# Four gated cross-attention layers: last layer's first two tiles prepared inside the routed experts, expert tokens weighed four ahead, statistics two tiles ahead

**Profile.** One profiled execution on the slowest core, in us unless ns is written; L12 is line 12 of the kernel. 1 busy time (PEld: TensorE's weight loads), 2 busy tenths in 40 slices (PEclk: granted clock), 3 DMA queues, 4 the chain that ended last, 5 costly groups with the idle time before them and its releaser, 6 DMA issues.

```text
span 506.4 us, 10977 instructions
## 1 busy us (share of the span) xinstructions
PE 473.3 (93%) x3904; PEld 335.0 (66%) x3908; DVE 339.1 (67%) x934; ACT 262.3 (52%) x915; POOL 108.7 (21%) x231
## 2 busy tenths in 40 slices
PE   8999799999999999999798999877999988999986
PEld 4556588888888888877432444775867654666653
DVE  1545778888998888797464442967973545767634
ACT  3444788887877787767200123206865333343531
POOL 1000011112224222310110001934220011145332
PEclk9999999999999999999999999999999999999999
DMA  8900400000000000000644431320000000000000
GB/s 228 330 26 3 166 1 2 2 1 2 2 2 1 2 1 1 2 1 5 206 129 144 147 126 41 110 99 1 3 0 1 2 0 1 3 4 1 3 23 22
DMA packets 12887, 23.35 MB, mean 46 GB/s; under 512 B 2017, under 2 KB 5057, under 8 KB 12449
## 3 DMA queue, kind: packets, MB, share of 16 engines
q1 hardware_dynamic: 12432, 22.33, 13.7%
q10 hardware_dynamic: 400, 0.31, 0.2%
HBM read 22.05 MB, written 0.59 MB: 45 GB/s over the span
## 4 chain that ended last, share of the span: by engine, by line
PE 79%; DVE 9%; issue 4%; POOL 4%; ACT 3%; POOLq 0%; DVEq 0%; ACTq 0%
PE psum L598 13%; PE psum L668 11%; PE psum L648 6%; PE psum L1169 5%; PE psum L1571 3%; PE psum L1172 3%; PE psum L1494 3%; PE psum L669 3%; PE psum L1481 3%; PE psum L286 2%; PE psum L309 2%; PE psum L1663 2%; PE psum L1706 2%; PE psum L323 2%; PE psum L289 2%
## 5 line engine op out<-in xcount | busy, mean ns | idle before, releaser
L623 ACT ACTIVATE E<-psum,nm 128x154 f32<-128x154 f32 x288 | 110.6, 396 | 49.3 <-DVE nm L613 24.7
L598 PE MATMUL psum<-G,xT 128*128 128x308 f32 x256 | 82.4, 428 | 0.0
L668 PE MATMUL psum<-VOM,PT 128*128 128x128 f32 x576 | 76.4, 275 | 0.5 <-DVE X L687 0.4
L668 PEld LDWEIGHTS psum<-VOM,PT 128*128 128x128 f32 x576 | 70.0, 192 | 1.0 <-DVE X L687 1.0
L623 ACT ACTIVATION_READ_ACCUMULATOR E<-psum,nm 128x1 f32 x288 | 60.6, 210 | 0.0
L635 DVE TENSOR_TENSOR NM<-E,rr 128x512 f32<-128x512 f32 x72 | 50.0, 694 | 2.5
L655 ACT ACTIVATE PT<-psum 128x640 f32<-128x640 f32 x72 | 50.6, 703 | 1.6 <-PE psum L649 1.6
L598 PEld LDWEIGHTS psum<-G,xT 128*128 128x128 f32 x256 | 41.8, 191 | 10.4 <-issue 5.8
L648 PE MATMUL psum<-cf_sb,NM 128*128 128x128 f32 x288 | 43.7, 274 | 4.1 <-ACT PT L655 3.2
L648 PEld LDWEIGHTS psum<-cf_sb,NM 128*128 128x128 f32 x288 | 34.0, 140 | 19.2 <-issue 8.9
L217 POOL TENSOR_SCALAR ve<-mv 128x1 f32<-128x1 f32 x40 | 9.1, 228 | 143.9 <-DVE mv L213 143.1
(11 more groups left out here) (274 smaller groups left out, 920.8 us busy)
## 6 DMA issues: line engine op xcount, KB each, us to landing
VOM<-r_rows SPq DMA_DIRECT2D x32, 256.0 KB, 3.4
VOM<-r_rows SPq DMA_DIRECT2D x32, 128.0 KB, 2.9
w_sb<-in_w SPq DMA_DIRECT2D x1, 2056.0 KB, 7.2
w_sb<-in_w SPq DMA_DIRECT2D x1, 1610.0 KB, 12.6
w_sb<-in_w SPq DMA_DIRECT2D x1, 1024.0 KB, 10.3
w_sb<-in_w SPq DMA_DIRECT2D x5, 192.0 KB, 7.0
w_sb<-in_w SPq DMA_DIRECT2D x3, 256.0 KB, 6.4
X<-in_x SPq DMA_DIRECT2D x1, 512.0 KB, 12.1
```

Of the source, the lines that this page charges most:

```text
L598: mm = pe.matmul(dst, lhs, G[l % 2][:, t // TPB, h:h + 2, :], start=True, stop=(l != 1))
L623: a = act.activation(E[:, u % 2, j, 0:KEYS], sview(u)[j // 2][:, (j % 2) * KEYS:(j % 2 + 1) * KEYS], ACT.Exp, bias=nm[:, u % 2, j:j + 1], ...
L668: pe.matmul(o, PT[:, u % 2, j, :], VOM[l % 2][:, t // TPB, 4 * g + j, :], start=(g == 0 and j == 0), stop=False)
```

**Starting point.**

| | us |
|---|---|
| median of 3 runs | 508.96 (508.04 to 509.97) |
| the profiled execution | 508.22, span 506.4 |
| TensorE busy | 473.3 (93%) |
| VectorE busy | 339.1 (67%) |
| ScalarE busy | 262.3 (52%) |
| GpSimd busy | 108.7 (21%) |
| TensorE's share of the chain that ended last | 79% |

**Task.**

```python
for l in range(4):          # ...
    x = x + tanh(g_xattn[l]) * xattn_l(layernorm(x), ctx)
    x = x + tanh(g_ffn[l]) * ffn_l(layernorm(x))
# xattn: softmax(q k^T * scale) v, projected; 16, 16, 4, 16 heads
# ffn 0: x8 = fp8(x); x8 @ fp8(w).T + bias
# ffn 1: rw = gate(x)  (16 experts, softmax of thresholded cosine similarity)
#        q, k, v = sum_e rw[e] * (x @ proj[e])       (64 channels each)
#        a = causal softmax attention; out = sum_e (rw[e] * a) @ o_proj[e]
# ffn 2: 2 shared and 16 routed experts, top 4 by router: sum_e p[e] * (gelu(x @ up[e]) @ down[e])
# ffn 3: r, k = sigmoid, squared relu of shifted mixes of x; out = r * (k @ W_v)
```

**Modification.**

- `dve_f1_weigh` (new) weighs the tokens for one expert. Four are weighed in the last iterations of the attention pipeline, and in the expert loop each pair of experts weighs for the pair after next, behind the gate's steps or the causal attention's step.
- In layer 1's gate the second half and the transposes stand earlier in the order.
- Layer 2's first tiles: the statistics stand two tiles ahead of the normalisation, and GpSimd's part is split likewise. GpSimd's preparation of layer 3's keys and values moves behind the attention of layer 2.
- Layer 3: both of the first two tiles are prepared beside sequence 1's routed experts. The three score products of tile 0 go to bank pairs 0, 4 and 2; the first stands ahead of the last down projection. The fill products of the first two iterations are fewer.

```diff
     def attention(layers, eng, kind, first, last):
...
-                first = layers[0] == 0 and i == 1
-                if not first:
-                    prepare(eng, kind, layers, i)
+                prepare(eng, kind, layers, i)
...
-                if first:
-                    prepare(eng, kind, layers, i)
                 for at, l in enumerate(layers):
                     gate(eng, kind, l, 0, i - at * TILES * per)
+                if layers[0] == 0 and n + 1 <= i <= n + 2:
+                    for r in range(2):
+                        dve_f1_weigh(eng, 2 * (i - n - 1) + r)
-    GATE = {(1, 0): dict(norm=22, logits=24, a=(24, 25, 26), exp=26, b=(28,), turn=31),
-            (1, 1): dict(norm=0, logits=4, a=(4, 5, 6), exp=7, b=(8,), turn=9)}
+    GATE = {(1, 0): dict(norm=22, logits=24, a=(24, 25, 26), exp=26, b=(27,), turn=28),
+            (1, 1): dict(norm=0, logits=4, a=(4, 5, 6), exp=6, b=(7,), turn=8)}
     def first2(eng, kind, o):
-        if 9 <= o <= 12:
+        if kind == "dve":
+            if 10 <= o <= 12:
+                dve_a_apply(eng, 2, o - 10)
+            if 8 <= o <= 11:
+                dve_a_stats(eng, 2, o - 8)
+        elif kind == "pool":
+            if 10 <= o <= 13:
+                pool_xbias(eng, 2, o - 10)
+            if 8 <= o <= 11:
+                pool_ln(eng, ln_index(2, o - 8))
+        elif 9 <= o <= 12:
             prepare(eng, kind, [2], o - 14)
     def first3(eng, kind, b, k):
-        if b == 1 and k in (3, 4, 5, 6):
-            prepare(eng, kind, [3], (3, 4, 5, 6).index(k) - 4)
+        if b == 1 and k >= 1:
+            prepare(eng, kind, [3], k - 5)
     def pe_f1_qkv(pe, b):
...
+            if r == 0:
+                pe.wait_ge(S["exps"], 2 + UNIT0[2])
+    def dve_f1_weigh(dve, r):
+        dve.wait_ge(in_r[r % 6], spread_count(r))
+        if r >= 4:
+            dve.wait_ge(S["qkv_psum"], r // 2 - 1)
+        dve.tensor_tensor(weighted[r % 4], YT[:, r // NE, 1:], spread[r % 6], ALU.mult).then_inc(S["ys_ready"], 1)
     def dve_f1_qkv(dve, b):
...
-        for e in range(NE):
-            r = NE * b + e
-            dve.wait_ge(in_r[r % 6], spread_count(r))
-            if r >= 4:
-                dve.wait_ge(S["qkv_psum"], r // 2 - 1)
-            dve.tensor_tensor(weighted[r % 4], YT[:, b, 1:], spread[r % 6], ALU.mult).then_inc(S["ys_ready"], 1)
+        for p in range(NE // 2):
             if b == 0:
-                if e < A1_REST:
-                    ahead(dve, "dve", 1, 4 * TILES + 4 + e)
-                gate(dve, "dve", 1, 1, e)
-            elif e % 2 and e > 1:
-                dve_f1_slot(dve, 0, e // 2 - 1)
+                for e in (2 * p, 2 * p + 1):
+                    if e < A1_REST:
+                        ahead(dve, "dve", 1, 4 * TILES + 4 + e)
+                    gate(dve, "dve", 1, 1, e)
+            elif p:
+                dve_f1_slot(dve, 0, p - 1)
+            for r in (NE * b + 2 * p + 4, NE * b + 2 * p + 5):
+                if r < OUT1:
+                    dve_f1_weigh(dve, r)
     def pe_f2(pe):
...
+            if n == NF2 - 2:
+                pe.wait_ge(S["gelu_ready"], NF2 - 1)
+                pe_s3(pe, 0, 0)
     def dve_f2(dve):
...
+            if n == NF2 - 2:
+                dve_max3(dve, 0, 0)
+    def s3_bank(t, g):
+        return (0, 4, 2)[g] if t == 0 else 0
     def pe_attention3(pe):
-        for i in range(TILES + 1):
+        pe.wait_ge(S["gelu_ready"], NF2)
+        pe.wait_ge(S["xupd"], BASE3 - 1)
+        pe_s3(pe, 0, 1)
+        pe_s3(pe, 0, 2)
+        pe_s3(pe, 1, 0)
+        pe.wait_ge(S["xupd"], BASE3)
+        pe_free1(pe, 1)
+        pe_mt(pe, 0)
+        pe_warm(pe, bank[7], 2)
+        pe_free2(pe, 1)
+        pe_xT3(pe, 2)
+        pe_st(pe, 0)
+        pe_s3(pe, 1, 1)
+        pe_q3(pe, 2)
+        pe_warm(pe, bank[7], 3)
+        pe_s3(pe, 1, 2)
+        pe_sr(pe, 0)
+        for i in range(2, TILES + 1):
...
     def dve_attention3(dve):
-        dve_a_stats(dve, 3, 1)
-        for i in range(TILES + 1):
+        dve_a_stats(dve, 3, 2)
+        dve_max3(dve, 0, 1)
+        dve_max3(dve, 0, 2)
+        dve_nhl(dve, 0)
+        for i in range(1, TILES + 1):
...
             pool_pre1_g2(pool)
-            pool_pre1_3(pool)
             for o in range(8, 16):
                 first2(pool, "pool", o)
             attention([2], pool, "pool", -1, 1)
             a2_tail(pool, "pool")
+            pool_pre1_3(pool)
```

More of the change, by code:

```diff
@@ L1563, in pe_s3 @@
             pe.wait_ge(S["g_sb"], KV0[4])
-        if 3 * t + g:
-            pe.wait_ge(S["max3"], 3 * t + g)
+        if t:
+            pe.wait_ge(S["max3"], 1 if (t, g) == (1, 0) else 3 * t + g)
         if g == 0 and t >= 5:
@@ L1570, in pe_s3 @@
             r = slice(64 * i, 64 * i + 64)
-            mm = pe.matmul(bank[i][:, 0:n * KEYS], qT[r, t % 3, :], K3[t // TPB][r, HEADS3[g], :], start=True, stop=True)
+            mm = pe.matmul(bank[s3_bank(t, g) + i][:, 0:n * KEYS], qT[r, t % 3, :], K3[t // TPB][r, HEADS3[g], :], start=True, stop=True)
         mm.then_inc(S["s3"], 1)
@@ L1577, in dve_max3 @@
         dst = nm3[:, t % 2, :].rearrange("p (i h) -> p i h", i=2)[:, :, HEADS3[g]]
-        dve.tensor_reduce(dst, psum[:, 0:2, 0:n * KEYS].rearrange("p i (h k) -> p i h k", h=n), AX.X, ALU.max,
+        at = s3_bank(t, g)
+        dve.tensor_reduce(dst, psum[:, at:at + 2, 0:n * KEYS].rearrange("p i (h k) -> p i h k", h=n), AX.X, ALU.max,
                           negate=True).then_inc(S["max3"], 1)
@@ L1832, in pe_attention3 @@
                 pe_s3(pe, i, 0)
-            if i == 0:
-                pe_warm(pe, bank[4], 4)
             pe_free1(pe, i)
@@ L1839, in pe_attention3 @@
                 pe_mt(pe, i - 1)
-            if i == 1:
-                pe_warm(pe, bank[7], 3)
             if pv:
@@ L1899, in act_attention3 @@
         act.activation(table[:, :], half[:, :], ACT.Exp)
-        for i in range(TILES + 2):
+        for i in range(1, TILES + 2):
             _, st, _, _, y = tiles(i, i - 1, i - 2, i - 3, i - 4)
@@ L1963, in pool_attention3 @@
     def pool_attention3(pool):
-        pool_ln(pool, ln_index(3, 1))
-        for i in range(TILES + 1):
+        pool_ln(pool, ln_index(3, 2))
+        for i in range(1, TILES + 1):
             _, _, _, wo, y = tiles(i, i - 1, i - 2, i - 3, i - 4)
```

**Forecast.** TensorE was taken to bound the kernel, so only its waits could be won: 3.7 + 1.5 + 4.4 = 9.6 us, taken as 9.0 for possible absorption in layer 2, giving 500.0 us, range 496.5 to 504.5.

**After the run.** New time over old: 0.9689, so faster.

The changed kernel takes 493.33 us (492.71 to 493.45), the kernel before beside it 508.67 us (508.04 to 509.97): a ratio of 0.9689 with a 95% interval of 0.9669 to 0.971, so 15.3 us less.

The account below looks back on a forecast made before the run.

Parts of the forecast that it names:

- The forecast for the expert projections: Layer 1: four weighings done ahead remove 4.7 us of TensorE waits, the gate's earlier order costs about 1.0; 3.7 us left.
- The forecast for layer 2's start: Start of layer 2: with statistics two tiles ahead on GpSimd, VectorE reaches the delayed weighing about 1.5 us earlier.
- The forecast for layer 3's start: Layer 3, update of x to first large exponential: about 9 us in place of 13.5, so 4.4 us gained.
- the three listed places: Layer 1's expert projections, layer 2's start and layer 3's start, where TensorE waits: 3.7 + 1.5 + 4.4 = 9.6 us.
- an absorption that did not come: Layer 2's own pipeline may absorb part of what arrives earlier, so 9.0 us was taken in place of 9.6.
- The way to a slower time: Layer 1: late broadcast rows or gate's transposes stalling attention lose the gain, 512 us; slower by over 0.5%: chance 0.04.

**Why the prediction was right in direction and too small.**

The main cause of the measured gain of 15.3 us is that TensorE lost waits in five places at once; the largest two are the expert projections of layer 1 (5.3 us less from their beginning to their end) and the start of layer 3 (4.8 us). With the weighing four ahead undone alone the kernel took 500.96 us in place of 493.33, and 498.69, 5.4 us more, in its one execution at a mean granted clock of 1.000; with the start of layer 3 undone alone it took 498.35.

**The forecast for the expert projections, 3.7 us net, named the right waits, and its net was met by luck.** It counted 4.7 us of waits to be won and 1.0 to be paid for the gate's earlier order. The stage won 5.3 us between 240.9 and 302.3 us, its own small gate wait of 0.6 us included, and lost 1.5 us ahead of it, where TensorE waits 1.9 us at 225 us for the first sequence's gate: 3.8 net. Both gross terms were too small, by about as much, and the two misses cancel. The gain, because a product that waits for its weighing also runs longer: two of them took 1.12 us with a wait ahead and four took 1.88 without. The price, because the wait was estimated and not read; the waits of TensorE for the gate came to 2.5 us. With the first sequence's gate weights transposed two steps later that wait of 1.9 us went, and another of 1.78 us, for a tile that ScalarE copies late from the same bank, came in its place: 493.23 us.

**The forecast for layer 2's start, 1.5 us, was low:** 2.2 us by the traces. GpSimd's chain (statistics of a tile only after the normalisation of the one before) was the right wait; its removal was not tried alone, but from the first update of x by layer 1's experts to layer 2's first scores pass 10.1 us in every kernel with the new order and 12.4 in both with the old.

**The forecast for layer 3's start, 4.4 us, was near, in part by luck:** 4.8 us by the traces, 5.0 by the run without it. It expected about 9 us in place of 13.5 from the update of x to the first exponential; it was 6.1, so 7.4 us less. Of these, about 1.1 are paid ahead of the update, where one score product now stands, and the rest of the difference to 4.8, about 1.5, goes in the second tile. So the stretch came out 3 us shorter than forecast, a loss that the forecast did not have took most of it back, and the two nearly cancel. The forecast had the second tile's maxima start at once; only the first did, and VectorE then idled 2.29 and 0.47 us for TensorE ahead of the other two.

**The step that failed is the list of places.** The prediction said that the change acts on three places where TensorE waits, and summed these. It gave no term to two more edits that were in the diff, worth 4.0 us together (2.4 and 1.6). They are most of the 6.3 us between the forecast gain of 9.0 and the measured 15.3; the three listed places make 1.2 (0.1, 0.7 and 0.4), an absorption that did not come 0.6, and about 0.5 lie between the spans and the medians.
- GpSimd's preparation of layer 3's keys and values moved away from the weighings for layer 1's output projections. The prediction did not mention it. But a pair of those weighings takes 3.33 us while GpSimd runs its products and 1.28 without, and TensorE waits for them (1.43 us at one of them in the kernel before). Moved back alone, the kernel took 495.91 us, 2.6 more; the move alone took the kernel before from 508.10 to 505.73 us in the fastest executions, 2.4 less. The stretch in which those weighings stand, from the end of the expert projections to the first update of x by them, takes 24.5 and 24.6 us in the two kernels with GpSimd's products beside them and 22.2 in the two without. In its new place, beside layer 2's experts, it slows VectorE too (one normalisation took 2.33 us in place of 0.35), and costs next to nothing: that stage went from 36.3 us (376.5 to 412.8) to 37.4 (366.5 to 403.9), and 1.0 of the difference is the score product put into it. The Trainium skill's page "SBUF — State Buffer", section "Who interferes with whom", says that a VectorE instruction with two inputs in SBUF contends with a GpSimd instruction that reads SBUF; by that rule these products had to collide, and the trace agrees with 3.33 against 1.28 us.
- VectorE's order in the second unit of layer 0. TensorE had waited 2.19 us there for a tile's normalisation, which stood behind a maximum and a softmax scaling. The old order alone, put back, cost 1.7 us (495.03 us).

**The prediction took 0.6 us off because layer 2's pipeline might absorb part of an earlier start; that did not come.** The changed kernel is 10.0 us ahead at layer 2's first scores and still 10.0 us ahead at its experts.

**The way to a slower time came only in a small part.** It was that the early weighings wait for their broadcast rows and hold up layer 1's last update, or that the gate's transposes stall the attention for several units: 512 us. The broadcast rows were there: the four early weighings took 2.49 us in one block, without a wait, and the update behind them started at 245.78 us (before: 245.86). The transposes did stall the attention, but once, for 1.9 us.

By stage the two traces differ by 14.8 us in all (1.6 at the start of layer 0, 1.5 lost to the gate, 5.3 in the expert projections, 2.4 in the output projections, 2.2 at layer 2's start, 4.8 at layer 3's), their spans by 14.7. The remaining 0.6 us of the medians may be TensorE's clock, which is not shown: in one series, executions of the kernel before at a mean granted clock of 1.000 took 508.1 to 508.4 us, at 0.997 509.7 to 509.9, at 0.992 511.0, but in another two at 0.996 took 507.9 and 508.9. The changed kernel's all lie within 0.8 us.

**What to carry to other kernels.**

Price every edit of a diff by the stage it leaves and the stage it enters, also one on an idle engine: whether its neighbours run longer beside it can be read from the mean times of the same instruction in two places. A chain of small waits can be worth its whole sum when the engine behind it is nearly full everywhere else; here no microsecond won early was lost later except where the change itself added a wait. A gate that is moved earlier needs its own critical path counted in the units it skips, and every resource it shares at the new step.

**What the runs showed of the hardware.**

GpSimd's products and VectorE's products slow each other: beside one another GpSimd's 128x1232 product took 2.54 to 2.64 us and VectorE's pair of 128x512 products 3.33 to 3.49; away from each other 2.25 and 1.28. The 2.25 us were measured beside other work of VectorE, of which one normalisation took 2.33 us in place of 0.35 and ended 0.2 us behind GpSimd's product (each from its own engine's timeline):

```profile
368.58 2.25 POOL L559 TENSOR_TENSOR G<-KT,cf_sb 128x1232 f32<-128x1232 f32 x1
...
368.71 2.33 DVE L251 TENSOR_SCALAR xf<-X,mvf,rstdf 128x128 f32<-128x128 f32 x1 [0.34 <-POOL rstdf L241]
```

TensorE's clock can fall right behind short waits. In the kernel with the weighing ahead undone TensorE was busy 1.81 of 3.0 us and then 1.13 of 2.0; the granted clock then read 0.65 and 0.50 in the next two stretches of 2 us, 0.50 being the lower of its two levels (1.2 in place of 2.4 GHz), and 1.00 in the stretch behind them. In the kernel with the old start of layer 3 the same happens behind that stage's wait (the column before the DMA share is the clock):

```profile
404.00:406.00 2.00, 0.31 (x2) 0.33 (x4) 1.38 (x2) 0.00 (x0) 0.52 (x2) 1.00 0.00 0
406.00:408.00 2.00, 2.00 (x8) 0.51 (x5) 1.23 (x2) 0.00 (x0) 0.00 (x0) 0.68 0.00 0
408.00:410.00 2.00, 2.00 (x7) 0.66 (x5) 0.28 (x2) 0.28 (x1) 0.74 (x2) 0.50 0.00 0
```

It does not come in every execution: the profile of the kernel before has both waits and a clock of 1.00 in every stretch. Likewise the wait of 1.9 us for the gate was followed by 0.68 and 0.50 in the profile with the weighing ahead undone and by 1.00 in that of the changed kernel. What decides between the two is open. The Trainium skill's page "TensorE: Matmul & The Clock Gate", section "Part 1: The HAM clock gate", says that the throttled state is the default and activity releases it; these rows agree as far as the clock falls right behind idle stretches and comes back under load.
